# First pair's q and k ahead of v, the output projection as one fp32 product, and the last group's routing steps one page earlier

### What does this kernel compute?

```
xn = layer_norm(layernorm(x));  Q, K, V = xn @ W.T + b;  gate = silu(xn @ Wg.T + bg)
h_t = alpha * h_(t-1) + k_t (x) v_t;   o_t = q_t . h_t          # 16 heads of 64
x  = x + layernorm(x) + (o * gate) @ WO.T + bO
u  = layernorm(x);  w = softmax(u @ Wr.T), top 2, rescaled to sum 1
x  = x + sum over the 2 experts of w_e * (silu(u @ W1_e.T) @ W2_e.T)
```

### What was edited?

Three parts. At the start, q and k of pair 0 are projected ahead of v, and VectorE forms their scaled versions ahead of the first v tiles; the chunks of the input weights come in that order. WO is loaded whole as fp32, is not split, and is multiplied in one fp32 matmul with og, which gets a second buffer; the splitting of og on ScalarE and VectorE, and of WO on ScalarE and GpSimd, goes. In the expert phase the last group's routing steps from `turn_u` on stand one page earlier on every engine.

```diff
--- before.py
+++ after.py
...
@@ -421,8 +421,7 @@
-        wo_hi = sb("wo_hi", [P, PAIRS, D], F32R)
-        wo_lo = sb("wo_lo", [P, PAIRS, D], F32R)
+        wo = sb("wo", [P, PAIRS, D])
...
@@ -444,7 +443,8 @@
-        og = sb("og", [P, GT])
+        og_all = sb("og", [P, 2, GT])
+        og = og_all[:, 0, :]
...
@@ -526,20 +523,18 @@
         out_sent = sem("out_sent")
 
         wi_h, wi_l = [w[:].rearrange("p a c -> p (a c)") for w in (wi_hi, wi_lo)]
-        wo_h, wo_l = [w[:].rearrange("p a c -> p (a c)") for w in (wo_hi, wo_lo)]
-        chunks = [(w_in, wi_h, wi_l, j * CH) for j in (3, 0, 1, 2)]
-        chunks += [(w_out, wo_h, wo_l, c) for c in range(0, CH, CHUNK)]
+        chunks = [(w_in, wi_h, wi_l, j * CH) for j in (0, 1, 3, 2)]
         chunks += [(w_in, wi_h, wi_l, j * CH + CHUNK) for j in (3, 0, 1, 2)]
         FIRST = len(chunks)
 
 
         a_flat = a_sb[:].rearrange("p w b r q -> p (w b r q)")
-        landing = [a_flat[:, i * CHUNK:(i + 1) * CHUNK] for i in range(6)]
+        landing = [a_flat[:, i * CHUNK:(i + 1) * CHUNK] for i in range(4)]
         landing += [v_sb[:, t, CHUNK:2 * CHUNK] for t in range(TG)]
         arrival = [(sem(f"chunk_in{n}"), 16) for n in range(FIRST)]
 
 
-        uses = [("z", 0)] + [("v", m) for m in range(TG)] + [("q", 0), ("k", 0), ("g", 0)]
+        uses = [("z", 0), ("q", 0), ("k", 0)] + [("v", m) for m in range(TG)] + [("g", 0)]
         for n in range(N):
             g, p = divmod(n, PAIRS)
             if n + 1 < N:
@@ -562,7 +557,7 @@
         for i in range(J):
             if i + 2 < J:
                 uses.append(("x", i + 2))
-            uses += [(kind, LAST) for kind, at in (("y", 0), ("u", 3), ("logits", 4), ("counts", 7)) if at == i]
+            uses += [(kind, LAST) for kind, at in (("y", 0), ("u", 2), ("logits", 3), ("counts", 6)) if at == i]
         place = {use: i for i, use in enumerate(uses)}
 
         def reader(use):
@@ -601,7 +596,8 @@
             sp.dma_start(al_row, alpha_row).then_inc(row_in, 16)
             sp.dma_start(x_all[:, 0:TG, :], xv[:, 0:TG, :]).then_inc(x0_in, 16)
             small = [(col[:], cols, cols_in), (bi[:], b_in, small_in),
-                     (bv[:], b_v.to_broadcast([P, CH]), small_in), (s.wr[:], w_router, small_in)]
+                     (bv[:], b_v.to_broadcast([P, CH]), small_in), (s.wr[:], w_router, small_in),
+                     (wo[:].rearrange("p a c -> p (a c)"), w_out, wo_in)]
             for n, (src, _, _, c) in enumerate(chunks):
                 sp.dma_start(landing[n], src[:, c:c + CHUNK]).then_inc(arrival[n][0], 16)
                 if n < len(small):
@@ -703,7 +699,7 @@
                 nc.gpsimd.indirect_dma_start(
                     s.back_hbm[:, :], bass.IndirectOffsetOnAxis(xs[:].bitcast(I32)[:, j % NX, D + 1:ROW], 0),
                     ys[:, j % NY, :], None, bounds_check=2 * s.T - 1, oob_is_err=False).then_inc(y_sent[j % NX], 16)
-                if j == 7:
+                if j == 6:
                     for i in range(2 * TG):
                         send_rows(nc, pool, s, LAST, *divmod(i, TG))
 
@@ -757,16 +753,10 @@
             def evac_scores(n, b):
                 act.wait_ge(sc_base, 2 * n + b + 1)
                 if n < 2:
-                    act.wait_ge(lo_done, 3 * (n + 1))
+                    act.wait_ge(lo_done, 3 + n)
                 else:
                     act.wait_ge(out_done, 2 * (n - 2) + b + 1)
                 nc.scalar.activation(a_sb[:, n % 2, b, :, :], sc[:, b, :, 0:3 * P], ACT.Copy).then_inc(a_copied, 1)
-
-            def og_upper(n):
-                act.wait_ge(og_raw, n + 1)
-                if n:
-                    act.wait_ge(wo_done, n)
-                nc.scalar.activation(og_hi[:], og[:], ACT.Copy).then_inc(og_high, 1)
 
             def y_out(g):
                 act.wait_ge(wo_done, PAIRS * (g + 1))
@@ -799,8 +789,6 @@
             for n in range(4, FIRST):
                 high(n)
             act.wait_ge(small_in, 3 * 16)
-            evac_gate(0)
-
             for n in range(N):
                 g, p = divmod(n, PAIRS)
                 more = g + 1 < G
@@ -829,14 +817,13 @@
                     weigh(nc, act, s, g - 1)
                     silu_next(nc, s, col[:, 0:1], 2)
                 evac_scores(n, 0)
+                if n == 0:
+                    evac_gate(0)
                 if p == 1 and g:
                     y_out(g - 1)
                 evac_scores(n, 1)
                 if n + 1 < N:
                     evac_gate(n + 1)
-                if n:
-                    og_upper(n - 1)
-            og_upper(N - 1)
             hidden(0)
             hidden(1)
             y_out(LAST)
@@ -844,16 +831,15 @@
                 if 2 <= i + 1 < J:
                     hidden(i + 1)
                 result(i)
-                if i == 0:
+                if i == 1:
                     root_of_rows(nc, act, s, LAST)
                     silu_next(nc, s, col[:, 0:1], 1)
-                if i == 1:
                     write_rows(nc, act, s, LAST, 0)
+                if i == 2:
+                    xt_out(LAST)
                 if i == 3:
-                    xt_out(LAST)
-                if i == 4:
                     write_rows(nc, act, s, LAST, 1)
-                if i == 6:
+                if i == 5:
                     weigh(nc, act, s, LAST)
                     silu_next(nc, s, col[:, 0:1], 2)
             for j in range(J - NX, J):
@@ -918,11 +904,13 @@
 
             def project_out(n):
                 g, p = divmod(n, PAIRS)
-                pe.wait_ge(og_ready, n + 1)
+                pe.wait_ge(og_raw, n + 1)
+                if n == 0:
+                    pe.wait_ge(wo_in, 16)
                 if p == 0 and g:
                     pe.wait_ge(s.y_ready, g)
-                three(ps_y[:], wo_hi[:, p, :], wo_lo[:, p, :], og_hi[:], og_lo[:], start=(p == 0),
-                      stop=(p == PAIRS - 1)).then_inc(wo_done, 1)
+                nc.tensor.matmul(ps_y[:], wo[:, p, :], og_all[:, n % 2, :], start=(p == 0),
+                                 stop=(p == PAIRS - 1)).then_inc(wo_done, 1)
 
             def turn_in(j):
                 pe.wait_ge(x_in[j % NX], 16 * (j // NX + 1))
@@ -1048,16 +1036,22 @@
                 pe.wait_ge(s.ident_ready, 1)
                 turn_z(0)
                 pe.wait_ge(lo_done, 1)
-                for m in range(TG):
+                proj(0, "q")
+                pe.wait_ge(lo_done, 2)
+                proj(0, "k")
+                pe.wait_ge(lo_done, 3)
+                for m in range(2):
                     value(m)
-                for j in range(3):
-                    pe.wait_ge(lo_done, 2 + j)
-                    proj(0, "qkg"[j])
 
                 for n in range(N):
                     g, p = divmod(n, PAIRS)
 
                     scores(n, 0)
+                    if n == 0:
+                        for m in range(2, TG):
+                            value(m)
+                        pe.wait_ge(lo_done, 4)
+                        proj(0, "g")
                     if n + 1 < N:
                         proj(n + 1, "q")
                         proj(n + 1, "k")
@@ -1104,11 +1098,11 @@
                     second(i)
                     if i == 0:
                         turn_y(LAST)
+                    if i == 2:
+                        turn_u(LAST)
                     if i == 3:
-                        turn_u(LAST)
-                    if i == 4:
                         logits(LAST)
-                    if i == 7:
+                    if i == 6:
                         counts(LAST)
 
             pe.wait_ge(wide_known, 1)
@@ -1160,15 +1154,11 @@
                 add_attention(nc, dve, s, g, src)
 
             def gated(n):
-                if n:
-                    dve.wait_ge(og_ready, n)
+                if n >= 2:
+                    dve.wait_ge(wo_done, n - 1)
                 dve.wait_ge(out_done, 2 * n + 2)
                 dve.wait_ge(gate_ready, n + 1)
-                nc.vector.tensor_tensor(og[:], ps_o[:], gate[:, n % 3, :], ALU.mult).then_inc(og_raw, 1)
-
-            def og_lower(n):
-                dve.wait_ge(og_high, n + 1)
-                nc.vector.tensor_tensor(og_lo[:], og[:], og_hi[:].bitcast(F32), ALU.subtract).then_inc(og_ready, 1)
+                nc.vector.tensor_tensor(og_all[:, n % 2, :], ps_o[:], gate[:, n % 3, :], ALU.mult).then_inc(og_raw, 1)
 
             def turned_in(j):
                 src = filled(dve, "x", j)
@@ -1258,24 +1248,19 @@
                                                       sc[:, b, :, 0:3 * P]).then_inc(lev_kept, 1)
 
                 split_xn(0)
+                nc.vector.reciprocal(pow_all[:, :, 0:16], pow_dn[:, :, 112:128])
+                nc.vector.tensor_copy(mid_k[:, :, 0:16], pow_dn[:, :, 112:128])
+                chain(nc.vector.reciprocal(mid_k[:, :, 16:32], pow_up[:, :, 0:16]))
+                dve.wait_ge(small_in, 3 * 16)
+                versions(0)
                 for m in range(TG):
```

(27 more changed lines are left out.)

### Where does the old version spend its time?

The page is one execution under the profiler, slowest core; times in us unless marked ns, Lnnn a source line. Parts: engine busy times, 40 slices in busy tenths (PEclk is TensorE's granted clock), DMA queues, the critical chain, the costliest instruction groups (busy, mean ns, idle before and its releaser), DMA issues.

```text
span 377.7 us, 12403 instructions
## 1 busy us (share of the span) xinstructions
PE 322.5 (85%) x4847; PEld 250.6 (66%) x4847; DVE 247.3 (65%) x668; ACT 201.6 (53%) x342; POOL 136.5 (36%) x238
## 2 busy tenths in 40 slices
PE   1368999999989999998999969997879987999910
PEld 0245667777766677766777746775679887999910
DVE  8667978778977987997797898877346611111106
ACT  6713765434697644678665425556376643555500
POOL 2473122222312157112218410312654577555520
PEclk9989999999999999999999998999989999999965
DMA  5920096687600001000001006000234717766137
GB/s 185 374 111 3 5 206 133 147 180 136 122 3 2 2 24 40 2 2 2 3 3 44 18 24 190 10 3 2 60 111 119 212 59 218 232 219 206 59 100 238
DMA packets 38108, 35.93 MB, mean 95 GB/s; under 512 B 3731, under 2 KB 29334, under 8 KB 37794
## 3 DMA queue, kind: packets, MB, share of 16 engines
q1 hardware_dynamic: 35058, 29.82, 29.5%
q0 software_dynamic: 2272, 4.24, 3.2%
q10 hardware_dynamic: 720, 1.05, 0.8%
HBM read 21.23 MB, written 14.32 MB: 94 GB/s over the span
## 4 chain that ended last, share of the span: by engine, by line
PE 61%; DVE 19%; ACT 7%; DMA 5%; issue 5%; SPq 2%; POOL 1%; DVEq 0%; POOLq 0%; ACTq 0%
PE ring L867 9%; PE sc L952 7%; PE ps_o L1040 7%; PE sc L939 7%; DVE qv L1192 6%; PE ring L869 6%; PE ring L868 6%; PE sc L975 5%; PE sc L983 4%; PE ps_o L1043 3%; DMA xs<-rows_hbm 2%; DMA v_sb<-back_hbm 2%; PE ps_y L867 2%; PE ring L880 2%; PE ps_y L869 1%
## 5 line engine op out<-in xcount | busy, mean ns | idle before, releaser
L675 POOL TENSOR_SCALAR_AFFINE_SELECT a_sb<-a_sb 128x256 f32<-128x256 f32 x128 | 50.3, 422 | 165.4 <-ACT a_sb L763 165.1
L1192 DVE SCALAR_TENSOR_TENSOR qv<-ring,bi,pow_all 128x256 f32<-128x256 f32 (+3 forms) x160 | 74.1, 530 | 17.7 <-PE ring L869 17.7
L763 ACT ACTIVATE a_sb<-sc 128x768 f32<-128x768 f32 x64 | 50.7, 806 | 42.4 <-PE sc L983 42.2
L754 ACT ACTIVATE gate<-ring,bi 128x512 f32<-128x512 f32 x32 | 22.1, 689 | 55.8 <-PE ring L869 55.8
L867 PE MATMUL ring<-xn_hi,wi_hi 128*128 128x512 f32 x96 | 45.4, 473 | 7.3 <-DVE v_sb L1155 5.0
L703 POOL DMA_INDIRECT back_hbm<-ys,xs x39 | 38.4, 985 | 36.0 <-ACT ys L785 33.6
L952 PE MATMUL sc<-w,ht 128*128 x312 | 42.6, 280 | 3.1 <-ACT ht L779 2.6
L1177 DVE COPY xt_page<-ring 128x128 f32<-128x128 f32 x39 | 11.2, 290 | 51.3 <-PE ring L930 51.2
L939 PE MATMUL sc<-xt_page,w_page 128*128 128x128 f32 x312 | 42.0, 278 | 0.8 <-issue 0.8
L952 PEld LDWEIGHTS sc<-w,ht 128*128 128x128 f32 x312 | 38.7, 195 | 4.1 <-issue 4.1
L1040 PE MATMUL ps_o<-a_sb,v_sb 128*64 128x256 f32 x256 | 40.3, 393 | 0.5 <-DVE og L1167 0.5
(11 more groups left out here) (158 smaller groups left out, 537.2 us busy)
## 6 DMA issues: line engine op xcount, KB each, us to landing
w_page<-in_w SPq DMA_DIRECT2D x39, 256.0 KB, 3.5
rows_hbm<-blank SPq DMA_DIRECT2D x8, 1040.0 KB, 7.7
xs<-rows_hbm SPq DMA_DIRECT2D x39, 65.0 KB, 3.0
w<-in_w SPq DMA_DIRECT2D x2, 1024.0 KB, 8.9
x_all<-in_x SPq DMA_DIRECT2D x4, 256.0 KB, 6.5
a_sb<-in_w_in SPq DMA_DIRECT2D x4, 256.0 KB, 4.2
v_sb<-in_w_in SPq DMA_DIRECT2D x4, 256.0 KB, 6.7
v_sb<-back_hbm SPq DMA_DIRECT2D x4, 256.0 KB, 6.1
```

Source lines behind the costliest of these rows:

```text
L675: last = nc.gpsimd.affine_select(out=diag, in_=diag, compare_op=ALU.is_ge, fill=0.0, base=0, pattern=[[0, 2], [1, P]], channel_multiplier=-1)
L763: nc.scalar.activation(a_sb[:, n % 2, b, :, :], sc[:, b, :, 0:3 * P], ACT.Copy).then_inc(a_copied, 1)
L1192: return nc.vector.scalar_tensor_tensor(out=dst, in0=src, scalar=bias, in1=table, op0=ALU.add, op1=ALU.mult)
```

### What were the times without the change?

| | before |
|---|---|
| median of 3 runs (lowest to highest) | 378.64 us (378.26 to 378.94) |
| the profiled execution | 379.53 us, span 377.7 us |
| PE / PEld busy | 322.5 / 250.6 us |
| DVE / ACT / POOL busy | 247.3 / 201.6 / 136.5 us |
| chain that ended last | PE 61%, DVE 19%, ACT 7%, DMA 5% |
| PE busy in 28 to 92 us (first group) | 62.6 of 64 us |
| PE busy in 92 to 204 us | 107.5 of 112 us |
| PE busy in 204 to 262 us | 53.4 of 58 us |
| PE busy in 276 to 324 us (first pages) | 40.9 of 48 us |
| mean granted TensorE clock | 0.966 |

### Faster or slower?

The kernel now needs 0.78% less time.

The changed kernel takes 377.12 us, the median of 15 runs (373.29 to 380.29), against 379.84 us (376.14 to 382.48, 15 runs) of the kernel before, timed beside it. The ratio is 0.9922 with a 95% interval of 0.9897 to 0.9947: 3.0 us less (2.0 to 3.9). Here and in the experiments the ratio and the saving leave out the slow runs, those more than 1.5% above the fastest of their kernel, so they are not exactly the quotient and the difference of the medians. The profiled execution has a span of 375.4 us, 2.3 us under that of before.

What follows compares the result with a forecast made beforehand. PE was taken to bound the attention almost everywhere, VectorE its start, the last group's routing around page 17. Terms of -2.2, +1.8, -2.2 and -1.6 sum to -4.2 us; leaning to less, 375.0 us was forecast, range 371.3 to 379.0.

Steps and rivals of the forecast that it cites:

- middle of the attention: Attention between start and end: dearer fp32 products, near +5.8 us, less 4 us of PE's waits won back; +1.8 us.
- The product's price: Output projection on PE: one fp32 product of 512 columns in place of three fp32r passes, +0.18 us in each of 32 steps.
- The relief of VectorE and ScalarE: Attention's groups: VectorE loses 0.70 us and ScalarE 0.64 us a step; PE wins back 4 us of waits in all.
- The end of the attention: Pairs 29 and 31: PE's waits for the splitting of og go, -2.2 us net of the dearer products.
- The start: q and k first: pair 0's scaled versions begin near 18 us, pair 1's only about 2 us sooner; -2.2 us.
- The expert phase: Routing ends about one page, 1.9 us, sooner, against PE's 4 us of waits for page rows; -1.6 us.
- The strongest way to the other side: Relief wins nothing in the attention's middle, moved routing steps hold up ScalarE's activations; about 380.0 us; slower given 0.14.

### Why the prediction came out right, point by point

The kernel became 3.0 us faster (2.0 to 3.9); 3.6 us was forecast. **The main cause is the removed splitting of og.** With the fp32 product alone in place the kernel took 2.4 us less (1.1 to 3.6), and the trace shows where: from the first scores of the last pair to the last y the time falls from 12.0 to 10.3 us, in every kernel that has this product and in none that lacks it. The rest fits the earlier start. No gain of the moved routing steps was measured in the whole: with them undone, the change still saves 2.9 us (1.4 to 4.4).

That the total came so near is in part luck. By its parts the forecast was -2.2 (start), +1.8 (middle of the attention), -2.2 (its end) and -1.6 us (expert phase); the profiles before and after have -1.2, about 0, -1.6 and 0. The middle came out nearly 2 us better than forecast, and that made up for the expert phase.

**The product's price, forecast +0.18 us in each of 32 steps.** Right, and slightly large: in the chain the three fp32r products of 512 columns take 0.71 us and the one fp32 product 0.86. The first group, bound by PE, grew by 1.3 us over 8 products. The Trainium skill, "FP8 and Floating Point Precision", section "TensorE Precision Notes", has true fp32 as four passes through the array; the trace agrees, with 0.86 us against 0.24 for one fp32r pass.

**The relief of VectorE and ScalarE, forecast 4 us against the dearer product.** Right in size, and partly from another place. PE's waits for the gate, for q and k and for og in the attention fell from 5.9 to 1.4 us, and with the fp32 product alone the attention up to the last pair's scores came out even, 233.5 us against 233.4, where +1.8 was forecast. The wait of 3.3 us behind v in the last group, from which I took a part of the relief, did not move: it is 3.3 us in both traces.

**The end of the attention, forecast -2.2 us.** It gave -1.6. The term was oversized by a quarter.

**The start, forecast -2.2 us.** Pair 0's versions came 5.9 us sooner, but v and the gate, now between the first scores and pair 1's q, took back all but 1.2 us of it, by two executions. Two further kernels with the old order started pair 1's versions 0.7 us sooner than the profile before had it, so some 0.5 us belongs to the order. With the order alone changed, the time fell by 1.6 us (0.3 to 2.9). By the profiles the term was too large; the timed interval still holds 2.2.

**The expert phase, forecast -1.6 us, is the step that failed.** The forecast said that the routing would end one page, 1.9 us, sooner, and shorten PE's waits for page rows. In the changed kernel it ended 2.3 us later than in the same kernel with this part undone (the last rows are sent at 305.8 against 303.5 us, both with the last y at 271.0), and the phase took 84.7 us, as before the change, against 82.7 with this part undone.

The diff shows what the forecast passed over. PE's transpose of the last group's rows (`turn_u`) moved one page up, but ScalarE's write of those rows, which feeds it, stayed behind page 1, and the square root with the two table loads around it went from page 0 to page 1, one page later. A place earlier in the program is not an earlier time when the step waits for something that did not move. PE came to the transpose in its own order and idled for 3.9 us. Of this, 1.6 us were a wait of ScalarE: the write goes into the buffer from which GpSimd was still sending the group before, and the last of those sends landed only at 279.2 us, 5.04 us behind its start. The other 2.3 us are left without that wait: ScalarE stands in its own chain ahead of the rows there, two loads of activation tables at 1.28 us each and the write at 1.65, with the next page's activation behind it in its queue.

Behind the idling the granted clock was 0.50 from 281.0 to 285.7 us, the lower of its two levels (1.2 GHz), and four products of a page took 1.71 us in place of 0.89. The Trainium skill, "TensorE: Matmul & The Clock Gate", section "What's actually happening", says that the throttled state is the default and that activity releases it; the trace agrees, with a granted clock of 0.99 from 276.0 to 279.3 us, into the idling, and half behind it. Against the kernel before, the waits for page rows and for activations fell by 4.9 us; the new wait took back 3.9 of it, and the longer stretch at half clock (4.7 us at 0.50 against 3.6 us at 0.56) most of the rest.

How far the routing was, in us behind the last y (one profiled execution each):

| | before | product and start, routing steps undone | the whole change | the whole change with a second buffer for the rows | routing steps alone |
|---|---|---|---|---|---|
| PE transposes the last group's rows | 11.4 | 10.2 | 10.0 | 8.3 | 8.6 |
| PE's products for the router | 13.7 | 12.5 | 14.5 | 12.3 | 11.9 |
| the last rows are sent | 33.7 | 32.5 | 34.7 | 32.3 | 34.2 |

In the two kernels on the right the write waited for no send, and the transpose came 1.9 us sooner than with the steps undone, or 2.8 sooner than before. Yet PE idled 2.3 and 2.4 us there, went on at half clock, and the last rows left 0.2 us sooner or 0.5 us later. So the step fails without the buffer as well: an earlier transpose does not bring an earlier end of the routing. Where the routing steps alone lost what lead they still had at the router's products stays open.

What the buffer itself costs is not shown. With a second one the whole change saved 5.6 us (3.0 to 8.1, 4 runs) instead of 3.0 (2.0 to 3.9), but the intervals meet, and in that execution the sends had landed 0.4 us before the write began, so that it would have waited for nothing in the old buffer too. The savings of the three parts alone, 1.6, 2.4 and 1.4 us, add up to 5.4, with intervals too wide to say that the parts stand in each other's way.

The strongest way to the other side that I named, routing steps that hold up ScalarE's activations, came in another form: PE waited 3.9 us for the rows, while its waits for activations fell from 2.6 to 0.7 us. The relief that it also needed to fail did not fail.

Left open: how much of the 1.2 us at the start is order and how much the execution, and why the drain, from the result of the last page but one, varied between 18.7 and 20.9 us among the seven traces, 0.5 us of it between before and after. Open too is whether the removed splitting also pays in the expert phase: with the routing steps at their old place, the two kernels that split og had a clock of 0.68 and 0.67 over some 5 us there, 5 us behind the last y, and the two that don't kept 1.00. The second buffer of og was not tried apart from the product.

### What carries over to other kernels?

Price an extra pass on the busiest engine together with what it removes around it: 0.15 us more a step on PE came out even, because the small waits that the removed splitting caused were worth as much, and the last steps, where nothing hides a chain across three engines, gained 1.6 us clear. Before moving a step up, look at what it will wait for at the new place, whether the step that feeds it on another engine moves too, and what stands behind it in that engine's order; an engine that comes early to a step whose input is not there idles, and can go on at half clock. A buffer that is shared with the group before adds a wait that differs between executions.

### What did the runs show of the hardware?

One idle stretch of PE can cost more than itself: behind the 3.9 us wait of the changed kernel the clock was 0.50 for 4.7 us, and a page's four products took 1.71 us instead of 0.89. Not every one does: with the fp32 product alone PE was busy for only 2.4 of the 5 us from 276.6 to 281.6, and the granted clock stayed at 1.00. In the seven traces the expert phase took 82.7 us where the granted clock stayed at 1.00 behind the last y, and 83.2 to 84.7 us in those with half clock in the phase. Where this stretch of the program was the same, half clock also came sooner or later: behind one and the same 3.3 us wait in the last group, the group took 41.7 to 42.0 us in six traces and 42.9 us in the seventh, whose window from 224 to 226 us was at 0.50 already. A difference of 1 us between two profiles can be that alone, and needs several timed runs.

Landings vary as well: the last send of group 2 landed 2.9 to 3.9 us behind its start in four traces and 5.04 us behind it in that of the changed kernel.
